# Two edits in a fused attention and mixture-of-experts layer: rows normalised one job behind their statistics in the shared part, and the last attention chunk's residual on VectorE with its scatters reordered

**Profiler page.** One profiled execution on the slowest core, in us unless ns is written; L12 is line 12 of the kernel. 1 busy time (PEld: TensorE's weight loads), 2 busy tenths in 40 slices (PEclk: granted clock), 3 DMA queues, 4 the chain that ended last, 5 costly groups with the idle time before them and its releaser, 6 DMA issues. The chain is left out here.

```text
span 1979.8 us, 26830 instructions
## 1 busy us (share of the span) xinstructions
PE 1791.8 (91%) x8625; PEld 1472.4 (74%) x8625; DVE 1305.1 (66%) x3316; ACT 693.4 (35%) x1200; POOL 706.9 (36%) x569
## 2 busy tenths in 40 slices
PE   7899999989899989999989898687999968889887
PEld 5678788878778878888867676566999956667665
DVE  5557675786686787686676787431688845556556
ACT  3244333334323333333333333233555532323221
POOL 2223210052141052141061152503777745433442
PEclk9999999999999999999999999889999988898898
DMA  5358965455645445655455663202899953222112
GB/s 196 126 214 330 350 242 198 149 194 209 245 161 185 167 171 201 222 199 179 166 192 198 222 217 128 66 22 95 293 323 318 320 179 92 82 71 82 61 46 76
DMA packets 139983, 355.78 MB, mean 180 GB/s; under 512 B 26582, under 2 KB 37718, under 8 KB 128344
## 3 DMA queue, kind: packets, MB, share of 16 engines
q1 hardware_dynamic: 101752, 309.33, 44.8%
q10 hardware_dynamic: 17632, 33.04, 4.7%
q0 software_dynamic: 20480, 11.94, 2.2%
HBM read 256.34 MB, written 153.09 MB: 207 GB/s over the span
## 5 line engine op out<-in xcount | busy, mean ns | idle before, releaser
L66 PE MATMUL a_q_ps<-a_wq,a_xq 128*128 128x512 f32 x512 | 203.2, 397 | 6.6 <-DMA a_wq<-wq_split 6.6
L1810 POOL DMA_INDIRECT s_got<-expert_rows,slot_all x128 | 136.6, 1067 | 185.8 <-DVE s_y L1916 127.6
L67 PE MATMUL a_q_ps<-a_wq,a_xq 128*128 128x512 f32 x512 | 202.8, 396 | 0.0
L68 PE MATMUL a_q_ps<-a_wq,a_xq 128*128 128x512 f32 x512 | 202.5, 396 | 0.0
L902 DVE SCALAR_TENSOR_TENSOR a_sq<-a_q_exp,a_sq 128x512 f32<-128x512 f32 x128 | 92.8, 725 | 154.6 <-ACT a_sq L693 153.5
L691 ACT ACTIVATE a_q_exp<-a_q_ps 128x512 f32<-128x512 f32 x128 | 76.7, 599 | 319.6 <-PE a_q_ps L68 278.2
L536 POOL TENSOR_TENSOR shared_weights<-a_raw,shared_weights 128x512 fp32r<-128x512 f32 x64 | 83.2, 1301 | 275.8 <-ACT shared_weights L673 275.4
L912 DVE SCALAR_TENSOR_TENSOR a_q_exp<-a_sq,a_ksum 128x128 f32<-128x128 f32 x512 | 178.5, 402 | 0.0
L927 DVE TENSOR_TENSOR a_st<-a_tr_ps,a_st 128x512 fp32r<-128x512 f32 x128 | 88.0, 688 | 104.7 <-ACT a_st L698 104.5
L519 POOL TENSOR_TENSOR a_rstd<-a_mv,a_power 128x1 f32<-128x1 f32 x32 | 17.7, 552 | 341.0 <-DVE a_mv L845 338.2
L562 POOL DMA_INDIRECT slot_rows<-a_x_norm,a_slot_of x112 | 119.3, 1065 | 48.8 <-issue 30.3
(11 more groups left out here) (304 smaller groups left out, 4994.8 us busy)
## 6 DMA issues: line engine op xcount, KB each, us to landing
a_wq<-wq_split SPq DMA_DIRECT2D x56, 1024.0 KB, 7.0
x_turned_split<-shared_weights SPq DMA_DIRECT2D x32, 512.0 KB, 2.6
a_xq<-x_turned_split SPq DMA_DIRECT2D x32, 512.0 KB, 5.3
slot_rows<-a_x_res SPq DMA_DIRECT2D x8, 2048.0 KB, 14.0
e_x_in<-slot_rows SPq DMA_DIRECT2D x32, 512.0 KB, 5.7
e_up<-in_up SPq DMA_DIRECT2D x32, 512.0 KB, 5.9
e_down<-in_down SPq DMA_DIRECT2D x32, 512.0 KB, 5.0
expert_rows<-e_y ACTq DMA_DIRECT2D x32, 512.0 KB, 6.2
```

Of the source, the lines that this page charges most:

```text
L66: pe.matmul(out, lhs[0], rhs[0], start=first, stop=False, skip_group_check=True)
L67: pe.matmul(out, lhs[0], rhs[1], start=False, stop=False, skip_group_check=True)
L68: return pe.matmul(out, lhs[1], rhs[0], start=False, stop=last, skip_group_check=True)
L1810: pool.indirect_dma_start(got[:, r, k, :], None, rows, bass.IndirectOffsetOnAxis(ap=slot_all[:, n, k:k + 1], axis=0), bounds_check=NSLOT - ...
```

**Old kernel.**

- time of 3 runs: 1993.05 us median, 1984.4 to 1993.72
- the profiled execution: 1981.63 us, span 1979.8 us, mean granted clock 0.95
- TensorE matmul (PE) busy: 1791.8 us (91%)
- VectorE (DVE) busy: 1305.1 us (66%)
- ScalarE (ACT) busy: 693.4 us (35%)
- GpSimd (POOL) busy: 706.9 us (36%)

**Reference program.**

```python
# x: (4, 1024, 512) float32
x = x + layernorm(attention(layernorm(x)))   # linear attention: elu+1 features, 16 heads, 4 key heads, D = 128
x = x + layernorm(ffn(layernorm(x)))

def ffn(h):                                   # 4096 tokens, 32 experts, 4 per token, capacity 256 slots
    topk_idx, topk_w = route_tokens(sigmoid(h @ gate_w.T), bias_corr)
    pos = ...                                 # place of the token among its expert's
    xe = zeros(E, CAP, D).at[e_flat, pos].set(h[tok], mode='drop')
    ye = einsum('ech,edh->ecd', relu2(einsum('ecd,ehd->ech', xe, up_w)), down_w)
    routed = (ye[e_flat, pos] * topk_w).reshape(T, K, D).sum(axis=1)
    shared = relu2(h @ shared_up_w.T) @ shared_down_w.T
    return routed + shared
```

**Patch.** In the shared part, what was one job (statistics, wait for the power, normalise, add the residual, store) is split. A slot now takes the statistics of row tile n and finishes the tile before it in the order of finishes. GpSimd does the power of an early ("old") tile before the gather of that slot and no longer behind it. `relu` and `hid` get two buffers, so ScalarE and VectorE may be a piece apart; the fills of the attention phase do the same with `sq`. In the last attention chunk, VectorE adds the residual and not GpSimd, its rows are loaded earlier, the 16 scatters of the chunk before are spread over other slots, two transposes go to another PSUM bank, `places` comes later in TensorE's order, and two fills trade places with slots.

```diff
+LATE_SCATTERS = {(0, 1): (0, 4), (0, 3): (4, 8), (1, 3): (8, 12), (2, 0): (12, 16)}
...
             slot(NCH, 2, 3)
+            slot(NCH, 3, 0)
             fill(5)
-            slot(NCH, 3, 0)
-            fill(6)
             slot(NCH, 3, 1)
             slot(NCH, 3, 2)
+            fill(6)
             slot(NCH, 3, 3)
...
# gpsimd, attention
-                if e1 is not None and (g, t) in ((1, 0), (1, 1)):
+                if e1 is not None and c < NCH and (g, t) in ((1, 0), (1, 1)):
                     residual(e1, (2 * t, 2 * t + 1))
...
+                    elif c == NCH:
+                        if (g, t) in LATE_SCATTERS:
+                            scatter(e2, *LATE_SCATTERS[g, t])
                     elif (g, t) in SCATTERS:
                         scatter(e2, *SCATTERS[g, t])
...
# vector, attention
+            def residual(e, tiles):
+                for t in tiles:
+                    dve.wait_ge(in_res[t % 2], 16 * (2 * e + t // 2 + 1))
+                    dve.wait_ge(d_y, TPC * e + t + 1)
+                    dve.tensor_tensor(acc[:, t, :], acc[:, t, :], x_res[:, t % 2, :], ALU.add).then_inc(mid, 1)
...
                         normal_output(e1, (2, 3))
+                        if c == NCH:
+                            residual(e1, (0, 1))
                     if (g, t) == (1, 1):
+                        if c == NCH:
+                            residual(e1, (2, 3))
                         statistics(e1, (0, 1), stats2, d_stat2, d_norm)
...
# scalar, fills of the attention phase
-                    act.wait_ge(d_fh, k)
+                    act.wait_ge(d_fh, max(k - 1, 0))
                     act.wait_ge(t_tr, LIVE)
-                    act.activation(sq[:, 0, :], q_exp[:, :], ACT.Square).then_inc(a_first, 1)
+                    act.activation(sq[:, k % 2, :], q_exp[:, :], ACT.Square).then_inc(a_first, 1)
...
# shared part
-        relu, hid = sb("relu", [P, CH]), sb("hid", [P, CH])
+        relu, hid = sb("relu", [P, 2, CH]), sb("hid", [P, 2, CH])
...
+        jobs = {}
+        for c in range(NB):
+            for f in range(FB):
+                jobs[c, f] = [n for n in (finish_due(c, f), OLD_AT.get((c, f))) if n is not None]
...
+        def before_it(n):
+            return finishes[f_at[n] - 1] if f_at[n] > 0 else None
...
# gpsimd
                 if (c, f) in OLD_AT:
+                    deviation(OLD_AT[c, f])
                     gather(g_at[OLD_AT[c, f]] + 2)
-                    deviation(OLD_AT[c, f])
...
# scalar
                 act.wait_ge(t_up, k + 1)
-                act.wait_ge(a_sq, k)
-                act.activation(relu[:, :], up_ps[f % 2][:, :], ACT.Relu).then_inc(a_relu, 1)
+                act.wait_ge(a_sq, max(k - 1, 0))
+                act.activation(relu[:, f % 2, :], up_ps[f % 2][:, :], ACT.Relu).then_inc(a_relu, 1)
                 act.wait_ge(a_relu, k + 1)
-                act.wait_ge(a_hid, k)
-                act.wait_ge(d_hid, k)
-                act.activation(hid[:, :], relu[:, :], ACT.Square).then_inc(a_sq, 1)
+                act.wait_ge(a_hid, max(k - 1, 0))
+                act.wait_ge(d_hid, max(k - 1, 0))
+                act.activation(hid[:, f % 2, :], relu[:, f % 2, :], ACT.Square).then_inc(a_sq, 1)
...
# vector
-                if finish_due(c, f) is not None:
-                    statistics(finish_due(c, f))
-                    finish(finish_due(c, f))
-                if (c, f) in OLD_AT:
-                    add_rows(OLD_AT[c, f])
-                    statistics(OLD_AT[c, f])
-                    finish(OLD_AT[c, f])
+                for n in jobs[c, f]:
+                    if before_it(n) is not None:
+                        finish(before_it(n))
+                    if old(n):
+                        add_rows(n)
+                    statistics(n)
                 if f % 2 == 1:
                     add_rows((c + FIRST) * TPC + f // 2)
```

More of the change, by code:

```diff
@@ L200, in phase_attention @@
         p_rstd1, p_rstd2 = sem("p_rstd1"), sem("p_rstd2")
-        d_y, p_mid, d_norm = sem("d_y"), sem("p_mid"), sem("d_norm")
+        d_y, mid, d_norm = sem("d_y"), sem("mid"), sem("d_norm")
         t_xn, a_xn = sem("t_xn"), sem("a_xn")
@@ L374, in load_res @@
                     sp.wait_ge(st_zero, 16 * 2 * G)
-                sp.wait_ge(p_mid, max(TPC * e + t - 1, 0))
+                sp.wait_ge(mid, max(TPC * e + t - 1, 0))
                 sp.dma_start(x_res[:, t % 2, :], d["x"][e * TPC + t, :, :]).then_inc(in_res[t % 2], 16)
@@ L431, in slot @@
                         keep_x(m)
-                    if g == 0 and e is not None:
+                    if g == 0 and e is not None and c < NCH:
                         load_res(e, 0)
@@ L443, in slot @@
                     if g == 1 and e is not None:
-                        sp.wait_ge(p_mid, TPC * (e + 1))
+                        sp.wait_ge(mid, TPC * (e + 1))
                         sp.wait_ge(st_mid, 16 * e)
@@ L466, in slot @@
                     load_turned(0)
+                if (c, g, t) == (NCH - 1, 3, 3):
+                    load_res(c, 0)
+                    load_res(c, 1)
                 if t == 3 and c == 0:
@@ L553, in residual @@
                     pool.wait_ge(d_y, TPC * e + t + 1)
-                    pool.tensor_tensor(acc[:, t, :], acc[:, t, :], x_res[:, t % 2, :], ALU.add).then_inc(p_mid, 1)
+                    pool.tensor_tensor(acc[:, t, :], acc[:, t, :], x_res[:, t % 2, :], ALU.add).then_inc(mid, 1)
             def scatter(e, first, last):
@@ L762, in slot @@
                 if e1 is not None and (g, t) == (2, 0):
-                    keep_turned_norm(e1, 1, kb_ps)
+                    keep_turned_norm(e1, 1, ka_ps if c == NCH else kb_ps)
                 if e1 is not None and (g, t) == (3, 0):
@@ L792, in slot @@
                 if e1 is not None and (g, t) in ((1, 3), (2, 3)):
-                    keep_turned_norm(e1, 0 if g == 1 else 3, kb_ps)
+                    keep_turned_norm(e1, 0 if g == 1 else 3, ka_ps if (c, g) == (NCH, 2) else kb_ps)
             def weight_high(i):
@@ L817, in fill @@
                     act.wait_ge(a_first, 3 * k + 1)
-                    act.wait_ge(d_fh, k)
+                    act.wait_ge(d_fh, max(k - 1, 0))
                     act.wait_ge(t_tr, LIVE)
-                    act.activation(sq[:, 0, :], q_exp[:, :], ACT.Square).then_inc(a_first, 1)
+                    act.activation(sq[:, k % 2, :], q_exp[:, :], ACT.Square).then_inc(a_first, 1)
                     act.wait_ge(a_first, 3 * k + 2)
                     act.wait_ge(t_fd, max(TPC * (k - 1), 0))
-                    act.activation(wq[:, k % 2, 0, :], sq[:, 0, :], ACT.Copy).then_inc(a_first, 1)
+                    act.activation(wq[:, k % 2, 0, :], sq[:, k % 2, :], ACT.Copy).then_inc(a_first, 1)
                 if 2 <= k < 2 + TPC:
@@ L987, in statistics @@
                     else:
-                        dve.wait_ge(p_mid, TPC * e + t + 1)
+                        dve.wait_ge(mid, TPC * e + t + 1)
                     dve.bn_stats(st_[:, t, :], acc[:, t, :]).then_inc(steps, 1)
@@ L1194, in fill @@
                     dve.wait_ge(t_fd, max(TPC * (k - 1), 0))
-                    dve.tensor_tensor(wq[:, k % 2, 1, :], sq[:, 0, :], wq[:, k % 2, 0, :].bitcast(F32),
+                    dve.tensor_tensor(wq[:, k % 2, 1, :], sq[:, k % 2, :], wq[:, k % 2, 0, :].bitcast(F32),
                                       ALU.subtract).then_inc(d_fh, 1)
@@ L1360, in slot @@
                 if t == 0:
-                    if g == 0 and e2 is not None:
+                    if g == 0 and e2 is not None and c < NCH:
                         pe.wait_ge(d_kv, tiles)
                         places(e2)
-                    if g == 2 and e1 is not None:
+                    if g == 2 and e1 is not None and c < NCH:
                         pe.wait_ge(d_kv, tiles)
@@ L1367, in slot @@
                         turn_norm(e1, 1, kb_ps)
+                    if g == 2 and c == NCH:
+                        turn_norm(e1, 1, ka_ps)
                     if g == 3 and e1 is not None:
@@ L1377, in slot @@
                     pe.wait_ge(a_k, 2 * keys_before(n + 1))
-                    pe.wait_ge(a_xn, TPC * e1 + 2)
+                    pe.wait_ge(a_xn, TPC * e1 + (1 if c == NCH else 2))
                     if makes(n):
@@ L1388, in slot @@
                     output(s - 2)
+                if (g, t) == (0, 0) and c >= NCH:
+                    places(e2)
                 if t == 0 and makes(n):
@@ L1430, in slot @@
                     if g == 2:
-                        pe.wait_ge(a_xn, TPC * e1 + 3)
+                        pe.wait_ge(a_xn, TPC * e1 + (2 if c == NCH else 3))
                     if makes(n):
                         pe.wait_ge(d_ml, made(n) * HPG + 1)
-                    turn_norm(e1, 0 if g == 1 else 3, kb_ps)
+                    turn_norm(e1, 0 if g == 1 else 3, ka_ps if (c, g) == (NCH, 2) else kb_ps)
             def first_up(k):
@@ L1782, in slot @@
             def slot(c, f):
```

(16 more changed lines are left out.)

**Forecast.** It took TensorE as the longest worker, starved by a wait inside VectorE's order. 63 us in the shared part plus 12 us in the last attention chunk gave 75 us, so 1993 - 75 = 1918 us, range 1898 to 1950 us.

**Effect.** New time over old: 0.9509, so faster.

The changed kernel took 1893.09 us (median of 4, 1890.78 to 1897.18) against 1993.38 us before on the same chips: a ratio of 0.9509, 95% interval 0.9477 to 0.9541, so about 98 us faster by the ratio (the two medians are 100.3 us apart). The forecast was 1918 us in a range of 1898 to 1950 us. The gain was 75 us as forecast and 98 us as measured. The profiled executions span 1979.8 and 1889.0 us, 90.8 us apart.

A forecast was written before the change was run, and what follows sets the result against it.

The forecast's parts named there:

- The cause named for the shared part: Shared part: VectorE stands 88.6 of 240 us at the normalisation, waiting for GpSimd's power behind four gathers, which starves TensorE.
- The two buffers let ScalarE run a piece ahead: Shared part: besides the split jobs, two buffers let ScalarE run a piece ahead; no size of its own was given.
- the shared part's term: Shared part: about 50 us saved in 240 us and about 14 in the other 100 us, 62 to 64 us.
- The clock's share: Shared part: a tenth of about 200 us busy time comes back with the clock, say 18 us after remaining gaps.
- The attention phase's 12 us: Last attention chunk: 12 us off TensorE's 17.0 us hole, as the residual leaves GpSimd and power waits for 8 scatters.
- the step that put all 12.0 us on the residual's addition: Last attention chunk: 12.0 us of TensorE's 17.0 us hole stems from the residual GpSimd did behind its scatters.
- The forecast's way to a slower end: Shared part: GpSimd's gathers set the pace, the split only moves waits and lengthens the tail; about 2005 us, slower chance 0.01.
- The other half of it: Attention chunk: fills no longer cover it, part of the slower end at about 2005 us, slower chance 0.01.

**Why the direction was right and the forecast gain too small.**

The forecast gave 75 us, 63 in the shared part and 12 in the attention phase; about 98 us came, 91 between the two profiled executions.

- **The cause named for the shared part is shown.** It said that VectorE stands at the normalisation, waiting for GpSimd's power behind four gathers, and that TensorE's down products starve behind it. VectorE's wait there was 125.3 us before and 10.1 us after, and TensorE's wait at its down products 49.5 and 7.6 us. With the statistics and the finish split and the old tiles' powers put ahead of their slot's gathers, but no second buffers and no attention edits, the kernel was 76.6 us faster (ratio 0.9615) and the shared part took 289.1 us, against 289.0 us in the full change and 369.0 us before. With the jobs whole and only the power of new tiles moved ahead of the gathers in GpSimd's queue, the wait of those tiles fell from 78.2 to 16.7 us and the kernel got 44 us faster, while the tiles left behind their gathers waited as long as ever (47.1 and 50.5 us). This is the main cause of the measured outcome: a wait for another engine's queue stood in VectorE's program order ahead of work that TensorE needed. What the old tiles' new place in GpSimd's queue is worth beside the split was not measured; the new tiles, whose place stayed, waited 78.2 us before and 10.1 us with the split.

- **"The two buffers let ScalarE run a piece ahead" was true and worth nothing.** With the second buffers for `relu` and `hid` alone, ScalarE's wait at the square fell from 112.3 to 39.3 us, and the time did not change (ratio 0.9989, interval 0.9968 to 1.001). ScalarE had been a follower of VectorE's stall.

- **The step that failed is the size of the shared part's term, 63 us where 80.0 were measured.** The forecast discounted TensorE's idle time (32 of 38.8 us), added a share for the clock (18 us) and spread the sum over 340 us. Two things were off. First, no discount was due: in the steady stretches TensorE was busy 45.00 of 45.00 us at a clock of 1.00, the level of 2.4 GHz. There 194 matmuls took 45.00 us, 0.232 us each, so the 781 matmul records of the 240 us that the forecast worked from (1660 to 1900 us) would take 181 us, an estimate, which makes 59 us and not 50. Second, the shared part lasts 369.0 us, so that the rest of it is 129 us and not 100, and it gave the other 21 us and not 14. Its ends, of which little was expected, gave too: the stretch up to the first closing addition went from 76.7 to 64.7 us, and the one after the last up product from 37.8 to 30.6 us. The way to size the term was by the floor: 1152 matmuls at 0.232 us are 267.3 us. The measured 289.0 us are these, 7.7 us of slower matmuls (most of it in the first 64 us, at a clock of 0.90), 7.6 us of waits for the low half of the hidden piece, and 6.4 us behind the last matmul.

- **The clock's share was counted right, but while VectorE set the pace it was not a price of its own.** The forecast set 0.253 us for a matmul of the shared part beside 0.204 us for one in the attention phase; that stretch has shorter matmuls among its 1408 (128x128 and 128x32 beside 128x512), and 128x512 ones alone took 0.232 us when fed. The sum used a tenth and not that ratio, and a tenth came. Busy time fell by 31.1 of 306.1 us in the shared part. Yet with the buffers alone the granted clock was 0.90, not 0.87, TensorE's busy time was 8.6 us less, and the part took 368.5 us, as long as before's 369.0. The lower clock followed the starving: with the power moved for new tiles alone TensorE idled 38.2 us of the part at a clock of 0.94, with the split 15.7 us at 0.98. The tie is not tight, as the same code of this part showed 0.87 in one trace and 0.90 in another. A mean such as 0.87 is a mixture of the two levels, 1.2 and 2.4 GHz, over the stretch; it was 1.00, the level of 2.4 GHz, where TensorE had no gaps. The Trainium skill, in "TensorE: Matmul & The Clock Gate", Part 1 on the clock gate, says of an array that has idled that "the default state is throttled, and activity releases the throttle"; the traces here agree, with 0.87 where TensorE idled 62.9 of 369.0 us and 1.00 where it idled none.

- **The attention phase's 12 us came, for more reasons than were named.** The forecast took off the wait of 12.0 us for the residual that GpSimd added behind its scatters. With only the attention edits the kernel was 12.3 us faster (ratio 0.9938, interval 0.9917 to 0.9958). Of TensorE's waits in that stretch, the hole ahead of the transposes fell from 17.0 to 5.5 us, and a second one, for the counts of earlier tokens, from 10.2 to 0.7 us, which goes with the later place of `places` in TensorE's order; that second one was overlooked, and no run has that edit alone. In two other traces of the old order it was only 5.9 and 5.7 us, with 3.5 us more at the attention's own transposes. In return two waits ahead of the last attention products appeared, 5.9 and 2.4 us. In all, the stretch from the last read of the queries to the first load of the experts went from 149.0 to 137.4 us.

- **In the hole ahead of the transposes the scatters' places counted more than the residual's engine.** So the step that put all 12.0 us on the residual's addition missed. Putting only the residual back on GpSimd made it 6.9 us; putting only the scatters back in their old slots made it 11.3 us, with the second power behind all 16 of them again (behind 8 in the full change). The two do not add up to the 11.5 us from 17.0 to 5.5. The differences in total time are within the intervals (0.9536 and 0.9541 against 0.9509), so their prices in us are not settled.

- **Rivals.** The forecast's way to a slower end, that GpSimd's gathers set the pace, falls: the gathers took 136.6 us before and 140.1 us after, and VectorE waited only 16.6 + 8.6 us for rows to land, in 80 us less time. These waits for rows are new but did not stop TensorE in the steady stretches. The other half of it, fills that no longer cover the last attention chunk, falls with the 12.3 us that the attention edits gained.

- **What stays open.** The gain is 98 us by the ratio and 91 us in the profiled pair. With 80 us in place of 63 the forecast's sum would have given 1901 us, inside its range; the other 8 us down to 1893 belong to no stage that the traces show. Some of it is in which execution was profiled: the one before took 1981.6 us, 12 us under its median, the one after 1890.8 us, 2 us under its own. Other executions of the kernel before had medians of 1989.55 us (15) and 1986.66 us (7). The shared part and the attention edits, each measured alone, sum to 89 us (3.85% + 0.62% of 1990 us), just under the interval of the whole (91 to 104 us), and in it once their own intervals are counted. No run tells whether the two together give a few us more.

**What to carry to other kernels.**

Look in an engine's program order for a wait on another engine's queue that stands ahead of work a third engine needs. Finish the job one slot later, or move the short operation ahead of the long ones in the queue that serves it; here the first, with the second for the early tiles, was worth 77 us, and the second for the other tiles alone 44 us. Size such a change by the floor of the bottleneck when it is fed (instructions times their fed duration, plus what start and tail add), not by its idle time less a discount and a clock share. A wait that is long but only follows the stall (ScalarE's 112 us) is worth nothing by itself.

**What the runs showed that was not expected.**

A higher granted clock gave next to nothing back while another engine set the pace of the shared part: TensorE's busy times of 306.1, 297.5 and 300.2 us at clocks of 0.87, 0.90 and 0.90 (before, with the second buffers alone, with the attention edits alone) went with 369.0, 368.5 and 366.7 us.

The profiled executions of all these kernels share the main part of the attention phase, and still ScalarE's last read of its queries began at 1229.0, 1229.9, 1230.1, 1232.2, 1232.8, 1235.9, 1237.6 and 1240.1 us. So 11 us between two traces is no evidence of an edit, if it is read as a time since the start. The length from there to the first load of the experts is steadier, but not by much: four traces of the same code had 148.9 to 152.8 us. From the first load of the experts to the first up product of the shared part the eight traces agree within 1.4 us (231.6 to 233.0).
